# Squares by ScalarE in the FP4 rounding of four activation tiles, a one-pass quantisation of batch 0, and a later maximum of the down weights

## The edit

For four activation tiles (batch 1's inputs, 512 columns; gated tiles 0 and 1 of batch 0 and tile 0 of batch 1, 704 columns each) the step that rounds to the grid is no longer made by five DVE instructions but by a product in two halves, a square of each half by ACT (written as bfloat16), a sum in two halves and a subtraction. The last gated tile keeps the old form. Batch 0's inputs are quantised in one pass of 512 columns, with the old form, where there were two passes of 256; its second group of attention outputs now follows both, ahead of the small preparations of layer 1. The maximum of the down weights goes behind the last `maxima` of layer 0.

```diff
+def fp4_quantize_squares(vec, step, need, src, n, small, f0, w, sq, grid, out, f0_ready, sq_done):
+    ...
+    need(step(vec.tensor_reduce(amax, wide(src), AX_X, ALU.max, apply_absolute_value=True)))
+    need(step(vec.tensor_scalar(scale, amax, -1.0 / 6.0, -1e-12, ALU.mult, ALU.min)))
+    need(step(vec.reciprocal(inv, scale)))
+    for i in range(2):
+        ...
+        f0_ready(vec.scalar_tensor_tensor(wide(f0[:, cols]), wide(src[:, cols]), -(1.0 - 2.0 ** -22),
+                                          inv[:, blocks].unsqueeze(2).to_broadcast([P, half, BLK]),
+                                          ALU.mult, ALU.mult))
+    for i in range(2):
+        cols = slice(i * half * BLK, (i + 1) * half * BLK)
+        sq_done(i)
+        last = step(vec.scalar_tensor_tensor(w[:, cols], sq[:, cols], SQUARE_BASE, f0[:, cols], ALU.add, ALU.add))
+    need(last)
+    need(step(vec.scalar_tensor_tensor(grid, sq, SQUARE_BASE, w, ALU.add, ALU.subtract)))
+    return vec.tensor_tensor(wide(out), wide(grid), scale.unsqueeze(2).to_broadcast([P, n, BLK]), ALU.mult)
...
+            def squares(name):                                  # on ACT
+                ...
+                for i in range(2):
+                    cols = slice(i * width, (i + 1) * width)
+                    act.wait_ge(sem("f0_ready"), 2 * j + i + 1)
+                    nc.scalar.activation(sq[:, cols], f0[:, cols], ACT.Square, scale=SQUARE
+                                         ).then_inc(sem("squared"), 1)
...
             transposed("OX1", 1)
             quantized(1, 0)
+            squares("H00")
             weight(2)
             for c in range(2):
                 silu_of(1, c, 0)
             hidden(0, 0)
+            squares("I1")
             quantized(0, 1)
             quantized(1, 1)
-            for c in range(2):
-                silu_of(0, c, 1)
+            silu_of(0, 0, 1)
+            squares("H10")
+            silu_of(0, 1, 1)
             hidden(1, 0)
+            squares("H01")
...
             for n in range(11, 15):                             # on DVE
                 maxima(0, n)
+            maxima(0, 15)
             weight_amax(2, "down")
-            maxima(0, 15)
             weight_scale(2)
             outputs(0, 0)
             weight_exponent(2)
             weight_step(2)
             add_projection(0)
-            quantize_input(0, 0)
+            quantize_inputs(0)
+            outputs(0, 1)
             for b in batches:
...
-            outputs(0, 1)
-            quantize_input(1, 0)
             for c in range(2):
                 hidden(0, c, 0)
             quantize_hidden(0, 0)
```

More of the change, by code:

```diff
@@ L59 @@
 PIECES = 4
+SQUARED = ("H00", "I1", "H10", "H01")
 def first_of(l, b, f):
@@ L99, in fp4_quantize @@
     return vec.tensor_tensor(wide(out), wide(grid), rep(scale), ALU.mult)
+SQUARE = (2.0 ** 23 / 12.0) ** 0.5
+SQUARE_BASE = round(2.0 ** 23 * 2.0 / 3.0 / 2.0 ** 14) * 2.0 ** 14
+def fp4_quantize_squares(vec, step, need, src, n, small, f0, w, sq, grid, out, f0_ready, sq_done):
+    amax, scale, inv = [c[:, 0:n] for c in small]
+    wide = lambda a: a.rearrange("p (b k) -> p b k", k=BLK)
+    half = n // 2
+    need(step(vec.tensor_reduce(amax, wide(src), AX_X, ALU.max, apply_absolute_value=True)))
+    need(step(vec.tensor_scalar(scale, amax, -1.0 / 6.0, -1e-12, ALU.mult, ALU.min)))
+    need(step(vec.reciprocal(inv, scale)))
+    for i in range(2):
+        blocks, cols = slice(i * half, (i + 1) * half), slice(i * half * BLK, (i + 1) * half * BLK)
+        f0_ready(vec.scalar_tensor_tensor(wide(f0[:, cols]), wide(src[:, cols]), -(1.0 - 2.0 ** -22),
[8 more added lines that the diff above has]
+    return vec.tensor_tensor(wide(out), wide(grid), scale.unsqueeze(2).to_broadcast([P, n, BLK]), ALU.mult)
 def two_layers(nc, x, ctx_t, mask, q_w, q_b, kv_w, kv_b, proj_w, proj_b, w_gate, w_up, w_down,
@@ L157, in two_layers @@
         small = [sb(f"small{n}", [P, 96]) for n in range(3)]
+        sq = sb("sq", [P, I], BF16)
         w_grid = sb("w_grid", [P, IC * C], F16)
@@ L916, in quantized @@
                      bank_of(name)[:, 0:KC * P].rearrange("p (c n) -> p c n", c=KC))
+            def squares(name):
+                j = SQUARED.index(name)
+                width = (T * C if name == "I1" else I) // 2
+                for i in range(2):
[3 more added lines that the diff above has]
+                                         ).then_inc(sem("squared"), 1)
             def bring_table(func):
@@ L1245, in add_projection, with squares_of @@
                 normalize("F", xr[b], b)
[L1247 to L1250, removed]
+            def squares_of(j):
+                return (lambda ins: ins.then_inc(sem("f0_ready"), 1),
+                        lambda i: dve.wait_ge(sem("squared"), 2 * j + i + 1))
             def quantize_inputs(b):
                 dve.wait_ge(sem(f"F_y{b}"), T)
+                if b == 1:
+                    fp4_quantize_squares(nc.vector, step, need, y[b][:, :, :].rearrange("p t c -> p (t c)"),
+                                         T * C // BLK, small, f0[:, 0:T * C], f1[:, 0:T * C], sq[:, 0:T * C],
+                                         grid[:, 0:T * C], f_q[b][:, :, :].rearrange("p t c -> p (t c)"),
+                                         *squares_of(SQUARED.index("I1"))).then_inc(sem(f"f_q_ready{b}"), T)
+                    return
                 fp4_quantize(nc.vector, step, need, y[b][:, :, :].rearrange("p t c -> p (t c)"), T * C // BLK, small,
@@ L1280, in quantize_hidden @@
                     return
-                fp4_quantize(nc.vector, step, need, hid[:, t, :], I // BLK, small,
-                             f0[:, 0:I], f1[:, 0:I], grid[:, :], hq[:, t, 0:I]).then_inc(sem(f"hq_ready{b}"), 1)
+                fp4_quantize_squares(nc.vector, step, need, hid[:, t, :], I // BLK, small, f0[:, 0:I], f1[:, 0:I],
+                                     sq[:, 0:I], grid[:, :], hq[:, t, 0:I], *squares_of(SQUARED.index(f"H{t}{b}"))
+                                     ).then_inc(sem(f"hq_ready{b}"), 1)
             def add_down(t, b):
```

## The program it belongs to

```
x = x + L0_attention(layernorm(x), ctx)          # 16 heads of 16, softmax over 256 keys
x = x + L0_ffn(layernorm(x))                     # below
x = x + L1_attention(layernorm(x), ctx, mask)
x = x + L1_ffn(layernorm(x))                     # 8-bit integers, ternary weight

def fp4_quant_dequant(x):                        # blocks of 16 along the last axis
    scale = max(abs(block).max() / 6, 1e-12)
    xn = block / scale                           # so |xn| <= 6
    q = nearest of {0, 0.5, 1, 1.5, 2, 3, 4, 6} to |xn|, with the sign of xn
    return q * scale

L0_ffn(x):   gate = q(x) @ q(w_gate).T;  up = q(x) @ q(w_up).T      # 256 -> 704
             return q(silu(gate) * up) @ q(w_down).T                # 704 -> 256
```

## Where the time went without the edit

| | |
|---|---|
| median of 3 runs | 179.38 us (177.69 to 179.53) |
| profiled execution's own time | 179.05 us |
| its span on the slowest core (core 4) | 177.2 us (all cores: 172.9 to 177.2) |
| granted TensorE clock, core 4; the others | 0.955; 0.977 to 0.990 |
| PE busy | 152.7 us (86%) |
| DVE busy | 142.8 us (81%), 307 instructions |
| ACT busy | 73.9 us (42%), 145 instructions |
| POOL busy | 55.1 us (31%) |

### Its profile

How to read it: one execution, slowest core, us unless ns; L and a number is a source line. 1 busy time by engine, 2 the same in 40 slices (tenths; PEclk the granted TensorE clock), 3 DMA queues, 4 the chain that set the end, 5 groups by cost and what they waited for, 6 DMA issues and landing times. The chain is left out here.

```text
span 177.2 us, 3692 instructions; the slowest of 8 cores (172.9 to 177.2 us)
## 1 busy us (share of the span) xinstructions
PE 152.7 (86%) x1366; PEld 104.8 (59%) x1366; DVE 142.8 (81%) x307; ACT 73.9 (42%) x145; POOL 55.1 (31%) x79
## 2 busy tenths in 40 slices
PE   5989999789976998997999997999889978886923
PEld 5978767456533453774777866778756643343711
DVE  2547897899999527689998899978999997857694
ACT  2022463355668419812043121141152278889200
POOL 8420639469697741498001000010020000001020
PEclk9999999999999659999789999999999999999985
DMA  5774689910000110000000000000911300000101
GB/s 144 179 234 100 172 197 236 225 19 6 4 2 0 50 44 0 4 0 0 4 0 0 2 0 4 0 0 18 128 32 26 68 5 1 11 2 0 63 0 59
DMA packets 14060, 9.03 MB, mean 51 GB/s; under 512 B 3735, under 2 KB 13593, under 8 KB 14042
## 3 DMA queue, kind: packets, MB, share of 16 engines
q1 hardware_dynamic: 10068, 5.25, 13.3%
q10 hardware_dynamic: 3974, 3.54, 7.7%
HBM read 5.05 MB, written 0.52 MB: 31 GB/s over the span
## 5 line engine op out<-in xcount | busy, mean ns | idle before, releaser
L1204 DVE TENSOR_REDUCE negmax<-banks 128x2 f32<-128x512 f32 x64 | 40.2, 682 | 1.6 <-PE banks L312 1.5
L853 ACT ACTIVATE probs<-banks 128x512 f32<-128x512 f32 x64 | 34.2, 602 | 15.0 <-PE banks L330 14.7
L523 PE MATMUL banks<-ident 128*128 128x128 f16 x400 | 29.9, 232 | 1.9 <-POOL ident L1069 1.9
L523 PEld LDWEIGHTS banks<-ident 128*128 128x128 f16 x400 | 26.3, 105 | 5.5 <-issue 2.7
L290 PE MATMUL banks<-w_gu,f_qT 128*128 128x352 f32 x64 | 19.7, 462 | 0.0
L354 PE MATMUL banks<-probs,v_aug 128*32 128x256 f32 x256 | 18.0, 400 | 1.0 <-ACT probs L853 0.6
L330 PE MATMUL banks<-q_stack,k_stack 50*128 50x256 f16 x128 | 12.1, 276 | 4.6 <-DVE negmax L1204 3.1
L290 PEld LDWEIGHTS banks<-w_gu,f_qT 128*128 128x128 f32 x64 | 11.9, 190 | 6.2 <-ACT f_qT L753 0.2
L1013 POOL TENSOR_TENSOR rstd_Q<-var_eps_Q,minus_half 128x1 f32<-128x1 f32 (+1 forms) x3 | 1.8, 597 | 37.7 <-DVE var_eps_Q L1122 37.7
L312 PE MATMUL banks<-k_stack,q_stack 48*128 48x256 f16 x128 | 12.5, 273 | 1.0 <-issue 0.4
L1013 POOL TENSOR_TENSOR rstd_L<-var_eps_L,minus_half 128x1 f32<-128x1 f32 (+1 forms) x3 | 1.8, 592 | 36.5 <-DVE var_eps_L L1122 36.5
(11 more groups left out here) (138 smaller groups left out, 275.3 us busy)
## 6 DMA issues: line engine op xcount, KB each, us to landing
k_stack<-k_parts SPq DMA_DIRECT2D x24, 64.0 KB, 2.9
q_stack<-q_parts SPq DMA_DIRECT2D x11, 64.0 KB, 5.3
nat_gate<-in_L_ffn_w_down ACTq DMA_DIRECT2D x1, 704.0 KB, 8.6
nat_gate<-in_L_ffn_w_gate SPq DMA_DIRECT2D x1, 640.0 KB, 9.4
nat_up<-in_L_ffn_w_up ACTq DMA_DIRECT2D x1, 640.0 KB, 6.1
xr<-in_x SPq DMA_DIRECT2D x2, 256.0 KB, 5.3
out<-y SPq DMA_DIRECT2D x4, 128.0 KB, 1.8
q_stack<-q_parts ACTq DMA_DIRECT2D x7, 64.0 KB, 2.9
```

The lines of the kernel that those rows point to most:

```text
L523: nc.tensor.matmul(bank(O_BANK)[:, half * N:half * N + P], ident16[:, :], ident16[:, :], start=True, stop=True)
L853: read(nc.scalar.activation(probs[:, h % 8, :], bank_of(name), ACT.Exp, scale=SCALE), name)
L1204: read(nc.vector.tensor_reduce(negmax[l][b][:, :, j, p], bank_of(name).rearrange("p (t k) -> p t k", t=T), AX_X, ALU.max, negate=True), name)
```

## On the chip

New time over old: 0.986, so faster.

The changed kernel takes 176.32 us (median of 4 runs, 175.78 to 177.11) against 178.53 us before (median of 4, 177.66 to 179.53): a ratio of 0.986, with a 95% interval of 0.981 to 0.991. That is 2.2 us less; the forecast was 1.1 us less.

A forecast was written before the change was run, and what follows sets the result against it. PE's own list was taken to bound the time from 107.6 us, DVE's savings counting only where PE waited before. Gains of 1.0 and about 0.8 us less 0.7 lost made 1.1 us: 179.4 to 178.3 us, range 176.2 to 179.8.

The forecast's parts named there:

- The later maximum: Ahead of the first attention outputs: last maxima about 0.5 us sooner, outputs about 1 us later; 0.7 us lost on PE.
- the sum on TensorE: PE's gains and losses up to 107.72 us: 1.0 and about 0.8 us less waiting, 0.7 us lost, 1.1 us in all.
- 1.0 us less waiting: At 83.65 us, PE no longer waits 1.00 us for the second tile's inputs, thanks to batch 0's one pass.
- about 0.8 us less: Just before 107.72 us, PE waits less for DVE: DVE done at about 105.5 us, PE by itself at 106.9.
- All behind 107.7 us moves up with it: After the feed-forward stretch PE's own list sets the time, so later work shifts earlier by the 1.1 us gained.
- ScalarE as a hold-up: Feed-forward block: waiting for squares, 1.5 us at batch 1's inputs behind copies, 1 us at the second gated tile behind SiLU.
- The net saving a tile: Each gated tile loses two exponent steps, 0.53 us each, but pays starts and a wait: net 0.6 us where ACT is free.
- The one pass: Batch 0's quantisation saves starts, fills DVE's 1.53 us idle, and ends PE's 1.00 us wait for the second tile's inputs.
- The strongest way to slower: ACT loads tables for squares and SiLU, 1.28 us each; three of four tiles delay DVE and PE, about 181.5 us; held unlikely.

## Looking back

### Why the prediction had the direction and half the size

**Main cause.** The time fell by 1.4% (ratio 0.986) because DVE's shorter work in layer 0's feed-forward block took away every wait of TensorE for DVE between the first transposes of quantised inputs and those of batch 0's second gated tile: this stretch went from 31.40 to 27.45 us. The squares alone took 2.47 us off it (on the five cores whose clock held in it) and the time to 0.987 of before; the one pass for batch 0 alone took 1.63 us off it and the time to 0.986; both without the later maximum brought 0.977. The later maximum works against them: alone it makes the kernel slower, 1.009.

**The step that failed: the sum on TensorE, "1.0 us less waiting" and "about 0.8 us less".** These 1.8 us were 3.95. The prediction read the slowest core and took TensorE's own list there as a floor: by itself it would reach the second gated tile at 106.9 us. That floor held slow work. TensorE ran at 1.2 GHz there from 86 to 90 us (granted clock 0.57), and 12 transposes took 2.42 us where core 0, at full clock, took 1.47. On core 0 and the other cores at full clock that time was waiting for DVE instead: 1.01, 0.85, 0.19 and 0.97 us, of which the prediction counted the first and the last. (The 0.85 us were for a bank that DVE's residual add had still to read.) The stretch was 31.4 us long either way, so DVE set it, and after the change TensorE's clock held through it on all eight cores. The chain of waits could not warn of this: it begins at 107.58 us and shows nothing ahead of it.

**A second step that failed: "All behind 107.7 us moves up with it".** From the end of the stretch to the end of the span six cores took 69.3 to 69.7 us, as before, but the two slowest 72.8 and 73.2: TensorE rested 2 us in layer 1's attention, and its clock then fell to 1.2 GHz. Without these two the slowest span would have been 173.4 us instead of 175.3.

**ScalarE as a hold-up: wrong.** The prediction had DVE wait 1.5 us for the squares of batch 1's inputs and 1 us for those of the second gated tile. It waited not at all and 0.24 to 0.25 us, on all eight cores. The copies ahead of the squares came early enough: on core 1 they end at 91.77 us, and the squares of batch 1's inputs start at 92.31, after ScalarE has waited 0.54 us for DVE.

**The net saving a tile: nearly right.** The rounding of a gated tile, from the start of its product to the start of its last multiplication, went from 3.90 to 3.01 us where no square was waited for and to 3.12 us where one was: 0.8 to 0.9 us saved, against an estimate of 0.6.

**The one pass: right in kind, and more than the reason given.** It filled DVE's rest (1.53 us before, 0.41 after) and saved starts, as predicted, and it also moved the second input tile away from GpSimd. Before, on core 0, DVE and then GpSimd:

```profile
73.21 0.41 DVE L90 TENSOR_REDUCE small<-y 128x16 f32<-128x256 f32 x1
...
75.18 0.98 DVE L94 TENSOR_SCALAR f<-f 128x256 int32<-128x256 int32 x1
...
77.04 0.94 DVE L97 SCALAR_TENSOR_TENSOR f<-f 128x256 f32<-128x256 f32 x1
```

```profile
71.95 4.06 POOL L1052 TENSOR_TENSOR w_grid<-wf 128x384 f16<-128x384 f32 x4
```

GpSimd works on to 79.66 us. Beside it, the first step on exponents took 0.98 us and the rounding sum 0.94 us; in the first tile of the same size, with GpSimd at rest, they took 0.29 and 0.43 us. In one pass the two tiles together need 0.43 and 0.69 us, ahead of GpSimd's work. The Trainium skill's page "SBUF — State Buffer" (Who interferes with whom) says that DVE and GpSimd share one pair of ports, which goes to one of them for a whole instruction, and that a reduction never contends; the 0.41 us reduction beside those steps agrees.

**The later maximum: loss under-sized.** The prediction took 0.7 us off for it, the delay alone. TensorE reached the transposes of the attention outputs 1.5 us later in the median (59.1 to 60.6 us), and then its clock fell to 1.2 GHz on all eight cores, so that the first transposes of quantised inputs came 3.1 us later (72.9 to 76.0). Against the other kernels with the old order, where they came at 73.6 to 74.1 us in the median, it is 2 to 2.5 us. On core 0 the way between the two took 15.38 us instead of 13.79, so the fall itself cost 1.6 us. With matmuls put into the wait the fall went away on all eight cores and the start went back to 73.9 us. The slowest core of before already had such a fall (16.51 us for the same way), which fits that the later maximum alone costs only 0.9% of the time. The Trainium skill's page "TensorE: Matmul & The Clock Gate" (Part 1: The HAM clock gate) says that the low clock is the default and activity releases it; the runs agree as far as TensorE was at work for 1.09 of 2 us ahead of the fall (core 0 after) and for all of it where the clock held (core 0 before).

**The strongest way to slower did not happen.** No table was loaded for the squares.

**The direction was partly luck.** The gain was counted 2.15 us too small (1.8 for 3.95) and the loss 2.4 us too small (0.7 for 3.1), and the two errors nearly cancel: a middle core gained 0.85 us, close to the forecast 1.1. The 2.2 us of the metric are more because the slowest core of before had already paid for a fall of the clock at the same place, and less than they could be because the slowest core of after paid for another one in layer 1. The prediction has neither.

### What to carry to other kernels

A list of one engine is no floor as long as its own instructions wait for the engine that is made faster: count every wait in the stretch, on a core that runs at full clock, since on the slow core here low-clock work covered waits. A stretch that is equally long on cores with a fast and a slow TensorE, as here, points to another engine. Where the metric is the slowest of eight cores, add up its way from start to end before and after, and a middle core's beside it: the two sums differed here. Moving a reduction behind work that is "needed sooner" also puts it ahead of what comes next; here it put 1.7 us ahead of outputs that TensorE needed, and TensorE's rest cost clock on top of delay. With several parts in a change, run each alone: two were worth 1.3 to 1.4% each, and the third cost 0.9%.

### What the runs showed of the hardware that was not expected

- Filling a rest of TensorE with matmuls took away the fall to 1.2 GHz at 60 us on all eight cores, but a fall at 138 to 148 us then came on seven cores instead of two; the time moved by less than the interval (0.983 against 0.986). That later fall came on the ten cores of 56 where TensorE had just rested 1.54 to 2.13 us, and the slowest of the transfers that the next matmul reads had taken 3.4 to 3.9 us to land (3.1 us or less on the others).
- Which cores fall is not the same from kernel to kernel with an unchanged stage: at 58 to 66 us it was core 4 before and cores 0 and 6 with the whole change less the later maximum, although the instructions ahead of it are the same; and on core 4 of before no rest stands from 57 to 59 us, only the wait of 1.36 us ahead of 56.8, which five other cores of before have too, and they kept their clock. What else decides on a fall stays open. In all seven profiled runs the slowest core is one that fell.
- ScalarE runs squares between SiLUs and copies without a table load: 0.49 us on average for 352 columns written as bfloat16 (core 0), against 0.46 us for a SiLU of that width.
